# Batch 0's query projection as three single-pass products, the key bias added in copies, and the queues reordered

**Profiler page.** How to read it: one execution, slowest core, us unless ns; L and a number is a source line. 1 busy time by engine, 2 the same in 40 slices (tenths; PEclk the granted TensorE clock), 3 DMA queues, 4 the chain that set the end, 5 groups by cost and what they waited for, 6 DMA issues and landing times.

```text
span 158.6 us, 2923 instructions
## 1 busy us (share of the span) xinstructions
PE 151.7 (96%) x996; PEld 110.9 (70%) x996; DVE 114.9 (72%) x348; ACT 85.8 (54%) x164; POOL 56.2 (35%) x110
## 2 busy tenths in 40 slices
PE   7988999999999989999999999999999999999993
PEld 7835467666555736455574697898998886899892
DVE  0567978996498858795489589686688849972832
ACT  3167344882445539446884655745426658927400
POOL 3691160299300000440001857666057652360000
PEclk9999959999999999999999999999999999999999
DMA  5999643424100440000000000000000000002204
GB/s 150 360 345 230 111 105 81 151 66 104 28 4 0 99 99 2 4 2 0 0 2 4 0 0 4 0 0 0 4 0 0 2 4 0 0 0 70 68 0 132
DMA packets 7134, 8.86 MB, mean 56 GB/s; under 512 B 848, under 2 KB 5200, under 8 KB 6992
## 3 DMA queue, kind: packets, MB, share of 16 engines
q1 hardware_dynamic: 6976, 7.76, 18.2%
q0 software_dynamic: 144, 0.92, 2.5%
HBM read 5.27 MB, written 1.05 MB: 40 GB/s over the span
## 4 chain that ended last, share of the span: by engine, by line
PE 87%; SPq 4%; DVE 4%; issue 1%; DMA 1%; ACT 1%; POOL 0%; DVEq 0%; POOLq 0%
PE turn L629 13%; PE turn L593 8%; PE score L539 7%; PE exp L566 6%; PE score L629 5%; PE turn L709 3%; SPq L417 3%; PE exp L629 3%; PE exp L494 2%; PE exp L485 2%; DVE max L1222 2%; PE exp L480 2%; PE exp L454 2%; PE score L542 2%; PE exp L641 2%; PE score L703 2%
## 5 line engine op out<-in xcount | busy, mean ns | idle before, releaser
L1051 POOL TENSOR_SCALAR var_eps<-mean_var 128x4 f32<-128x4 f32 x16 | 3.7, 232 | 82.7 <-DVE mean_var L1125 82.5
L1222 DVE TENSOR_REDUCE max<-score 128x4 f32<-128x308 f32 x64 | 27.2, 470 | 4.7 <-PE score L539 3.0
L865 ACT ACTIVATE probs<-exp 128x512 f32<-128x512 f32 x40 | 22.7, 596 | 8.0 <-PE exp L568 7.7
L788 ACT ACTIVATE x_hat<-x_sb,minus_mean_rstd,rstd 128x128 f32<-128x128 f32 x46 | 19.4, 484 | 10.4 <-POOL minus_mean_rstd L1056 10.3
L539 PE MATMUL score<-k_stack,q_stack 96*128 96x320 f32 x64 | 22.3, 409 | 1.8 <-DMA q_stack<-lo 1.1
L566 PE MATMUL exp<-q_stack,k_stack 128*128 128x512 f32 x48 | 19.6, 453 | 0.0
L539 PEld LDWEIGHTS score<-k_stack,q_stack 96*128 96x128 f32 x64 | 12.2, 205 | 7.5 <-DVE max L1222 3.7
L1119 DVE BATCH_NORM_STATS2 bn_stats<-x_sb 128x6 f32<-128x128 f32 x64 | 14.6, 280 | 3.9 <-DMA x_sb<-in_x 3.7
L1054 POOL TENSOR_TENSOR rstd<-var_eps,minus_half 128x4 f32<-128x4 f32 x16 | 16.6, 1039 | 0.0
L593 PE MATMUL turn<-probs,v_block 128*32 128x512 f32 x128 | 15.6, 599 | 0.0
L1060 POOL TENSOR_SCALAR x_hat<-x_sb,mean_var,rstd 128x128 f32<-128x128 f32 x16 | 12.9, 807 | 0.0
(11 more groups left out here) (211 smaller groups left out, 327.8 us busy)
## 6 DMA issues: line engine op xcount, KB each, us to landing
q_stack<-hi SPq DMA_DIRECT2D x24, 64.0 KB, 2.0
late_sb<-in_late SPq DMA_DIRECT2D x1, 1395.5 KB, 9.8
x_sb<-in_x SPq DMA_DIRECT2D x4, 256.0 KB, 5.2
k_stack<-in_selector POOLq DMA_DIRECT2D x1, 896.0 KB, 10.7
q_stack<-lo SPq DMA_DIRECT2D x12, 64.0 KB, 2.0
out<-x_sb SPq DMA_DIRECT2D x3, 256.0 KB, 2.3
ints_sb<-in_ints SPq DMA_DIRECT2D x1, 576.0 KB, 5.4
masks_sb<-in_masks SPq DMA_DIRECT2D x1, 307.0 KB, 5.0
```

Of the source, the lines that this page charges most:

```text
L788: last = nc.scalar.activation(xh[:, b, t], xs[:, b, t], ACT.Identity, bias=shift[:, b, t:t + 1], scale=rstd[:, b, t:t + 1])
L865: nc.scalar.activation(pr[:, b % 2, c], M.bank(key)[:], ACT.Exp, scale=HD ** -0.5).then_inc(M.freed_sem(key), 1)
L1222: nc.vector.tensor_reduce(mx[:, b, t, HG * g:HG * g + HG], s_[:, :, 0:KV], AX.X, ALU.max).then_inc(M.freed_sem(key), 1)
```

**Old kernel.**

| what | before |
|---|---|
| time, median of 3 runs | 159.4 us (159.38 to 160.07) |
| profiled execution, own time | 160.4 us |
| its span | 158.6 us |
| PE busy | 151.7 us (96%) |
| DVE busy | 114.9 us (72%) |
| ACT busy | 85.8 us (54%) |
| POOL busy | 56.2 us (35%) |
| mean granted PE clock | 0.989 |

**Reference program.**

```python
def _L0_xattn_ref(query, key_value, Wq, bq, Wk, bk, Wv, bv, Wo, bo):
    Q = query @ Wq.T + bq
    K = key_value @ Wk.T + bk
    V = key_value @ Wv.T + bv
    ...
    scores = jnp.einsum('bhqd,bhkd->bhqk', Q, K) / np.sqrt(HEAD_DIM)
    scores = jnp.where(causal[None, None], scores, -jnp.inf)
    attn = jax.nn.softmax(scores, axis=-1)
    out = jnp.einsum('bhqk,bhkd->bhqd', attn, V)
    out = out.transpose(0, 2, 1, 3).reshape(B, SQ, D_MODEL)
    return out @ Wo.T + bo
...
x = x + _L0_xattn_ref(_layernorm(x, axis=-1), ctx_1024, ...)   # 16 heads, causal
x = x + _L0_ffn_ref(_layernorm(x, axis=-1), ...)               # 128 -> 512 -> 128, ternary weights
x = x + _L1_xattn_ref(_layernorm(x, axis=-1), ctx_1024, ...)   # one head
x = x + _L1_ffn_ref(_layernorm(x, axis=-1), ...)               # 128 -> 384 -> 128, gated
```

**Modification.**

- Batch 0's queries: the weight and the transposed x are each split into a high and a low part (a new copy on ACT and a new subtraction on DVE for each), and the four float32 products become twelve single-pass ones: high x high, low x high, high x low for each group. Groups are taken in pairs. The parts of the weight lie in the buffer of the later gate and up weights, so POOL's fill of that buffer waits for the last query product.
- The keys of batches 1 to 3: the two bias products are gone; the bias is added on ACT and DVE as they take the keys out of PSUM, each in two instructions rather than one.
- Batch 0's bias travels with the first load; its product no longer waits for the load of the key weights.
- The order of steps is changed in all queues, the banks of many steps are others (`ELSEWHERE`), and `STREAM` has other places: 36 extra products before, 32 after.

```diff
-FIRST = {"ident": P, "wq0x3": G * 96, "bq0x3": G}
-EARLY = {"wk0": G * 96, "bk0": 96, "headmask": HG, "ctx0": KV}
-NEXT = {"ctx": B * KV, "wq0": P, "bq0": 1}
+FIRST = {"ident": P, "wq0x3": G * 96, "bq0x3": G, "bk0": 96}
+EARLY = {"wk0": G * 96, "headmask": HG, "ctx0": KV}
+NEXT = {"ctx": B * KV, "wq0": P, "bq0": 1, "bk0x3": G}
...
         ("k0", 0), ("xT", 0, 0), ("q0", 0), ("q0", 1), ("q0", 2), ("q0", 3), ("s", 0, 0, 0), ("s", 0, 1, 0),
-        ("s", 0, 2, 0), ("s", 0, 3, 0), ("xT", 0, 1), ("s", 0, 0, 1), ("s", 0, 1, 1), ("s", 0, 2, 1), ("s", 0, 3, 1),
-        ("q", 1), ("k0", 1), ("s", 0, 0, 2), ("k0", 2), ("s", 0, 1, 2), ("s", 0, 2, 2), ("s", 0, 3, 2),
-        ("s", 0, 0, 3), ("s", 0, 1, 3), ("s", 0, 2, 3), ("s", 0, 3, 3), ("v0", 0), ("xT", 0, 2), ("m", 0), ("v0", 1),
-        ("p", 0, 0), ("q", 2), ("s", 1, 0, 0), ("p", 0, 1), ("s", 1, 0, 1), ("s", 1, 0, 2), ("s", 1, 0, 3),
+        ("s", 0, 2, 0), ("s", 0, 3, 0), ("xT", 0, 1), ("s", 0, 0, 1), ("s", 0, 1, 1), ("s", 0, 2, 1), ("k0", 1),
+        ("s", 0, 3, 1), ("q", 1), ("k0", 2), ("s", 0, 0, 2), ("s", 0, 1, 2), ("s", 0, 2, 2), ("s", 0, 3, 2),
+        ("s", 0, 0, 3), ("s", 0, 1, 3), ("s", 0, 2, 3), ("v0", 0), ("s", 0, 3, 3), ("xT", 0, 2), ("m", 0), ("v0", 1),
+        ("p", 0, 0), ("p", 0, 1), ("q", 2), ("s", 1, 0, 0), ("s", 1, 0, 1), ("s", 1, 0, 2), ("s", 1, 0, 3),
         ("p", 0, 2), ("s", 1, 1, 0), ("s", 1, 1, 1), ("p", 0, 3), ("s", 1, 1, 2), ("s", 1, 1, 3), ("s", 1, 2, 0),
-        ("p", 0, 4), ("s", 1, 2, 1), ("p", 0, 5), ("s", 1, 2, 2), ("s", 1, 2, 3), ("p", 0, 6), ("at", 0, 0, 0),
-        ("s", 1, 3, 0), ("s", 1, 3, 1), ("v0", 2), ("s", 1, 3, 2), ("p", 0, 7), ("s", 1, 3, 3), ("p", 0, 8),
-        ("at", 0, 0, 1), ("m", 1), ("p", 0, 9), ("v0", 3), ("s", 2, 0, 0), ("xT", 0, 3), ("p", 1, 0), ("s", 2, 0, 1),
...
-STREAM = {("m", 0): 6, ("s", 1, 2, 0): 1, ("p", 0, 7): 1, ("s", 1, 3, 3): 1, ("s", 3, 3, 2): 1,
-            ("xT", 1, 2): 1, ("sim", 2): 3, ("xT", 3, 0): 2, ("y", 2, 2, 0): 9, ("sim", 3): 5, ("gu", 0, 1): 4,
-            ("xT", 3, 1): 2}
+STREAM = {("s", 0, 1, 1): 4, ("s", 0, 1, 2): 3, ("s", 0, 1, 3): 2, ("m", 0): 7, ("s", 1, 0, 2): 1,
+            ("s", 1, 1, 2): 1, ("h", 0, 0): 1, ("pT", 2): 3, ("y", 2, 2, 0): 9, ("sim", 3): 1}
...
+        wq_hi, wq_lo = gu_w[:, 0:384], gu_w[:, 384:768]
...
-                nc.tensor.matmul(M.bank(key)[0:96, 0:gs * nb * KV].rearrange("p (g x) -> p g x", g=gs),
-                                 E["bk0"][0:G, :],
-                                 ident[0:G, g0:g0 + gs].unsqueeze(2).broadcast_to([G, gs, nb * KV]),
-                                 start=True, stop=False, skip_group_check=True)
+                if n == 0:
+                    nc.tensor.matmul(M.bank(key)[0:96, 0:gs * nb * KV].rearrange("p (g x) -> p g x", g=gs),
+                                     E["bk0"][0:G, :],
+                                     ident[0:G, g0:g0 + gs].unsqueeze(2).broadcast_to([G, gs, nb * KV]),
+                                     start=True, stop=False, skip_group_check=True)
+                    pe.wait_ge(early_in, 16)
                 for g in range(gs):
                     last = nc.tensor.matmul(o[:, g], E["wk0"][:, (g0 + g) * 96:(g0 + g + 1) * 96], src,
-                                            start=False, stop=g == gs - 1, skip_group_check=True)
+                                            start=n > 0, stop=n > 0 or g == gs - 1, skip_group_check=True)
                 last.then_inc(M.full_sem(key), 1)
 
             def queries0(g):
 
-                if g == 0:
-                    M.wait_taken(pe, ("xT", 0, 0))
-                M.claim(pe, ("q0", g))
-                nc.tensor.matmul(M.bank(("q0", g))[0:96, :], E["wq0x3"][:, g * 96:(g + 1) * 96], xt[:, 0],
-                                 start=True, stop=True).then_inc(M.full_sem(("q0", g)), 1)
+                def product(j, w, x, start=False, stop=False):
+                    return nc.tensor.matmul(M.bank(("q0", j))[0:96, :], w[:, j * 96:(j + 1) * 96], x[:, 0],
+                                            start=start, stop=stop)
+
+                if g % 2 == 0:
+                    if g == 0:
+                        pe.wait_ge(x0hi_done, 1)
+                        pe.wait_ge(wq0hi_done, 1)
+                        pe.wait_ge(wq0lo_done, 1)
+                    for j in (g, g + 1):
+                        M.claim(pe, ("q0", j))
+                        product(j, wq_hi, hi, start=True)
+                        product(j, wq_lo, hi)
+                    if g == 0:
+                        M.wait_taken(pe, ("xT", 0, 0))
+                product(g, wq_hi, lo, stop=True).then_inc(M.full_sem(("q0", g)), 1)
...
+            def x0_hi():
+                M.wait_full(act, ("xT", 0, 0))
+                nc.scalar.activation(hi[:, 0], M.bank(("xT", 0, 0))[:], ACT.Copy).then_inc(x0hi_done, 1)
+
...
-                nc.scalar.activation(k_all[:, at:at + w], M.bank(key)[0:96, 0:w], ACT.Copy).then_inc(khi_done, 1)
+                if n == 0:
+                    nc.scalar.activation(k_all[:, at:at + w], M.bank(key)[0:96, 0:w], ACT.Copy).then_inc(khi_done, 1)
+                    return
+                wg = REST * KV
+                act.wait_ge(next_in, 16)
+                for g in range(2):
+                    gg = 2 * (n - 1) + g
+                    last = nc.scalar.activation(k_all[:, at + g * wg:at + (g + 1) * wg],
+                                                M.bank(key)[0:96, g * wg:(g + 1) * wg], ACT.Identity,
+                                                bias=E["bk0x3"][0:96, gg:gg + 1])
+                last.then_inc(khi_done, 1)
...
+            act.wait_ge(first_in, 16)
+            nc.scalar.activation(wq_hi, E["wq0x3"], ACT.Copy).then_inc(wq0hi_done, 1)
             x_hat(0, 0)
             keys_hi(0)
-            copy_xT(0, 0)
+            x0_hi()
             place_keys_first(3)
             queries0_hi((0,))
             queries0_hi((1,))
             x_hat(0, 1)
             queries0_hi((2,))
+            act.wait_ge(late_in, 16)
             queries0_hi((3,))
             copy_xT(0, 1)
             q_hi(1)
             keys_hi(1)
+            keys_hi(2)
             x_hat(0, 2)
-            keys_hi(2)
...
+            M.wait_full(pool, ("q0", G - 1))
...
+            def wq0_lo():
+                dve.wait_ge(first_in, 16)
+                dve.wait_ge(wq0hi_done, 1)
+                nc.vector.tensor_tensor(wq_lo, E["wq0x3"], wq_hi.bitcast(F32), ALU.subtract).then_inc(wq0lo_done, 1)
+
+            def x0_lo():
+                dve.wait_ge(x0hi_done, 1)
+                nc.vector.tensor_tensor(lo[:, 0], M.bank(("xT", 0, 0))[:], hi[:, 0].bitcast(F32),
+                                        ALU.subtract).then_inc(M.freed_sem(("xT", 0, 0)), 1)
+
...
             def keys_lo(n):
 
                 dve.wait_ge(khi_done, n + 1)
+                if n:
+                    dve.wait_ge(next_in, 16)
                 w = (G if n == 0 else 2 * REST) * KV
                 at = 0 if n == 0 else G * KV + (n - 1) * w
                 mid = k_all[32:64, at:at + w]
-                nc.vector.tensor_tensor(mid, M.bank(("k0", n))[32:64, 0:w], mid.bitcast(F32),
-                                        ALU.subtract).then_inc(M.freed_sem(("k0", n)), 1)
+                if n == 0:
+                    nc.vector.tensor_tensor(mid, M.bank(("k0", n))[32:64, 0:w], mid.bitcast(F32),
+                                            ALU.subtract).then_inc(M.freed_sem(("k0", n)), 1)
+                    return
+                wg = REST * KV
+                for g in range(2):
+                    part_ = mid[:, g * wg:(g + 1) * wg]
+                    gg = 2 * (n - 1) + g
+                    last = nc.vector.scalar_tensor_tensor(part_, M.bank(("k0", n))[32:64, g * wg:(g + 1) * wg],
+                                                          E["bk0x3"][32:64, gg:gg + 1], part_.bitcast(F32),
+                                                          ALU.add, ALU.subtract)
+                last.then_inc(M.freed_sem(("k0", n)), 1)
 
...
             ln_stats(0, 0, 0)
             ln_stats(0, 0, 1)
+            wq0_lo()
             x_hat_tile(0, 0)
             ln_stats(0, 1, 0)
             ln_stats(0, 1, 1)
             keys_lo(0)
+            x0_lo()
             place_keys_first(range(3))
             queries0_lo(0)
             queries0_lo(1)
             maxima(0, 0, 0)
             maxima(0, 1, 0)
             maxima(0, 2, 0)
+            queries0_lo(2)
             maxima(0, 3, 0)
             maxima(0, 0, 1)
             maxima(0, 1, 1)
-            queries0_lo(2)
             ln_stats(0, 2, 0)
             maxima(0, 2, 1)
+            ln_stats(0, 2, 1)
             maxima(0, 3, 1)
-            ln_stats(0, 2, 1)
```

More of the change, by code:

```diff
@@ L209 @@
         "k1": SCORE, "kq": SCORE, "bq": SCORE, "v1": SCORE, "p": EXP, "k0": EXP, "q": EXP, "pT": EXP}
[L210 to L228, removed]
@@ new lines @@
```

(135 more changed lines are left out.)

**Outcome.**

| what | before | after |
|---|---|---|
| time, median of 20 executions | 159.42 us (159.20 to 161.75) | 159.14 us (157.77 to 162.51) |
| profiled execution, own time | 160.4 us | 160.33 us |
| its span | 158.6 us | 158.4 us |
| PE / DVE busy | 151.7 / 114.9 us | 148.1 / 115.6 us |
| mean granted PE clock in the profile | 0.989 | 0.978 |

What follows compares the result with a forecast made beforehand. TensorE (PE) was taken to set the pace where the change acts, VectorE close behind; 1.2 us from batch 0, 1.0 us from fewer extra products and 0.4 us from new order made 2.6 us off 159.4: 156.8 us, range 154.4 to 159.0.

Steps and rivals of the forecast that it cites:

- Taking away 1.9 us of bias products: Batch 0's stage: both bias products of the later keys, 0.94 us each on the chain, come off: 1.9 us less.
- Half a microsecond from the queries: Batch 0's query projections: twelve single-pass products, 2.8 us for 3.75 us, 1.0 us less, of which waits return perhaps half.
- 0.7 us won back from the clock: Second key step, 1.68 us against 0.95 us, partly at 1.2 GHz: less stalling and extra products may win back 0.7 us.
- 1.2 us charged for nine extra products between the scores: Batch 0's scores: nine extra products at 0.14 us each cost 1.2 us, set against the gains there.
- 1.4 us from the later orders and the list: Past batch 0's maxima: twelve fewer extra products win 1.0 us, the new order of batches 1 and 2 maybe 0.4 us.
- 1.2 us won by the time batch 0's maxima are done: Batch 0 as a whole: 3.1 us removed, less extra products and VectorE's added work, leaves 1.2 us won.
- The slower outcome that was thought possible: Late in the kernel PE idles, falls to 1.2 GHz for some 4 us; batch 0 gains under 1 us: 160.6 us; slower 0.08.

**Why the prediction was wrong.**

The kernel became 0.7% faster (ratio 0.9932, 0.9908 to 0.9955; the medians of all 20 executions are 159.42 and 159.14 us) where 156.8 us, 1.6% faster, was forecast with a range of 154.4 to 159.0 us. The direction was right, the size and its source were not.

**The main cause.** The gain comes from the new orders and banks and the changed list of extra products, not from the two changed computations. With both computations undone and only orders, banks and list kept, the kernel took 157.9 us, 1.3 us below the kernel before (159.2 us) and equal to the changed kernel where that kept its full clock of 2.4 GHz (158.0 us). Each computation change alone in the old order made it slower: a median of 160.9 us for the bias in the copies, 161.4 us for the single-pass queries. Much of that is lost clock; at an equal granted clock the losses are 0.2 us (160.5 against 160.3 us, at 0.989) and 0.9 us (160.06 against 159.2 us, a single execution at 1.00). What remains of the 1.3 us, 0.3 us by the medians, is what the lost clock left: the changed kernel kept 2.4 GHz throughout in 4 of 20 executions, the one with the computations undone in 8 of 10, the kernel before in 26 of 35. So the two computations won nothing at full clock and cost about 1.2 us of the median (159.14 against 157.92 us).

**Taking away 1.9 us of bias products: the step that failed.** The prediction put TensorE's products on the path that sets the end of batch 0, credited all 1.9 us, and, with VectorE "close behind", left some 0.5 us of its sum for VectorE's added work and wait. In the changed kernel the chain from 13.9 to 22.3 us is VectorE's queue: maxima, statistics, the low parts of queries and keys. Moving the bias into VectorE's copy lengthened that queue (the two instructions of a key step take 0.82 us, the one before them 0.63 us, twice over). The freed product time became idle time: with the bias change alone, TensorE waited 2.7 us for VectorE ahead of the scores (0.6 us before), and the turning of batch 0's maxima began 1.0 us later. The row that was read, VectorE busy 3.11 of 4 us, was a stretch in which TensorE ran at half clock for most of the time and VectorE waited for it; the stretches beside it in the kernel before have 3.83 and 3.60 us (the columns are the stretch, its length, and the busy time of PE, PEld, DVE, ACT and POOL, then the granted clock):

```profile
16.00:20.00 4.00, 4.00 (x13) 1.63 (x12) 3.83 (x14) 1.24 (x2) 0.75 (x3) 1.00 0.60 107
24.00:28.00 4.00, 3.73 (x30) 2.99 (x29) 3.60 (x12) 1.74 (x3) 0.00 (x0) 1.00 0.32 71
```

**Half a microsecond from the queries: wrong sign in the old order.** The twelve products were forecast at 2.8 us in place of 3.75 us, with half of the gain given back. They kept TensorE at work for 2.1 us and, after an idle time of 0.9 us, for 1.2 us more: 3.3 us, so the products themselves were already undersized by half a microsecond. The idle time is the larger miss: the second pair of groups must wait for a copy by ScalarE and one by VectorE (0.69 and 0.76 us) that free the first group's bank. From the end of the copy of x to the first score tile it took 4.18 us instead of 3.80 us with the query change alone, 0.4 us more where 0.5 us less was forecast. That kernel took 160.06 us in its one execution at full clock, 0.9 us more than before.

**0.7 us won back from the clock: it wasn't there, and the opposite came.** The trace of the kernel before shows four products at 1.68 us instead of 0.95 us, at a granted clock of 0.57. But that profiled execution took 160.4 us against a median of 159.4 us: it was one of the minority with such a stretch, and most executions of before had none to win back. The table of times before had both numbers. In the changed kernel TensorE waited 1.8 us for a score bank at 20.5 us and then ran at 0.50; with eleven more products filling that wait, and nothing else changed, the clock stayed at 1.00 and the time at 157.9 us (157.6 to 158.0). So in the changed kernel it is this idle time that lets the clock fall, at a price of 1.1 to 1.2 us of the median (159.14 against 157.91 and 158.0 us). It is not the only way down: in the kernel before the clock fell at about 20.5 us although TensorE had been busy for 4.00 of 4 us from 16 to 20 us and no wait for another engine since 10 us was longer than 0.3 us. What lets it fall there stays open. The Trainium skill ("TensorE: Matmul & The Clock Gate", section "A second HAM failure mode: psum-queue depth-cycling") describes frequent short idling between groups of products that cycle through PSUM banks, and a clock that swings between two levels; the changed kernel shows the levels (1.00 and 0.50), with a single wait of 1.8 us for a bank.

**1.2 us charged for nine extra products between the scores: also wrong.** Where they stand, the changed kernel's chain is VectorE's queue, and eleven products more in TensorE's wait behind them cost nothing; the nine themselves were not taken out in any run. The error went the other way and hid part of the ones above: without this charge the forecast would have been further off.

**1.4 us from the later orders and the list: right in sign, and too small.** The maxima of batches 0 and 3 are turned at these times, first in the kernel before (27.25 us, and four products that start from 72.6 to 72.9 us), then in the changed kernel with both computations undone (26.99 and 71.27 us):

```profile
27.25 0.66 PE turn L577 x4
...
L577 PE MATMUL exp<-first_sb,max_hi_lo x4: 272/273/300, 72.6 to 72.9; 128*128 128x128 f32 x4
```

```profile
26.99 0.66 PE L576 MATMUL score<-first_sb,max_hi_lo 128*128 128x128 f32 x4 [0.44 <-DVE max_hi_lo L1247]
71.27 0.63 PE L576 MATMUL score<-first_sb,max_hi_lo 128*128 128x128 f32 x4
```

That is 44.3 us with the new orders against 45.3 us; from there to the end of the span it is 84.9 us against 86.0 us. Together that is 2.1 us, where 0.4 + 1.0 us was forecast. The shorter list alone, from the second layer on in the kernel before, gave 0.6 us at full clock and not 1.0 us: part of the missing products turned into a wait for ScalarE, whose table load is 1.28 us on the chain of the changed kernel. That leaves some 1.5 us for the orders, against 0.4 us. The direction was right thanks to this term, the smallest of the sum, and not to what was expected of batch 0; so far it was luck.

**1.2 us won by the time batch 0's maxima are done: none of it came.** The new orders and list win only 1.3 us in all at full clock, so some 0.9 us of the 2.1 us must be lost in batch 0. This is an estimate, as no trace of the kernel before at full clock was taken. From the start of turning batch 0's maxima to its end that kernel needs 158.6 - 27.25 = 131.4 us, and its executions at full clock have spans of 157.4 us, so there the maxima would be turned from about 26.0 us. The kernel with the query change alone, traced at full clock, supports it: it needs 131.5 us for the same part. Against 26.0 us stand 27.0 us with the new orders alone and 26.7 us with the new computations too and TensorE's wait filled, so batch 0 lost 0.7 to 1.0 us. Which move in its order costs this stays open, and so does the share of each single move in the later orders.

**The slower outcome that was thought possible,** at 160.6 us, had TensorE idle and the clock fall late in the kernel. In the profiled execution it fell in batch 0, behind a wait that the change itself makes. The 9 executions that lost more of the clock (0.979 and less) did take 160.1 us and more.

**Ruled out:** ScalarE's new 2.08 us wait for a late load looked like a cause in the trace. With the wait put back to its old place the kernel took 157.8 to 158.1 us at full clock, as without that move, and TensorE's wait for a score bank was still 1.8 us.

**What to carry to other kernels.**

Before products are credited as a gain, follow the chain of the stage with them gone: where a second engine's queue is nearly full, as VectorE's here with 3.8 of 4 us, the saving turns into idle time, and idle time of TensorE can cost its clock. Filling the one long wait that a change creates can then be worth more than the saving itself: here it took the median from 159.1 to 157.9 us, while the two changed computations won nothing at full clock. And compare the profiled execution's own time with the median before reading a slow stretch of it as something every execution pays.

**What the runs showed of the hardware.**

- In the changed kernel one wait of TensorE of 1.8 us, between score products of a stage where it was busy for only 2.2 of 4 us, was followed by nearly 7 us at 1.2 GHz (granted clock 0.50 from 24 to 28 us, 0.80 and 0.84 in the 4 us on either side); the same kernel kept 2.4 GHz in 4 of 20 executions, and in 5 of 5 (one at 0.998) with the wait filled.
- The clock can also fall without such a wait: in the kernel before it was 0.57 from 20 to 24 us, behind 4 us in which TensorE was busy throughout.
- Execution times lie on steps: for the kernel before 159.2 us at clock 1.00, 160.2 us at 0.989, 161.7 us at 0.977.
- Half-clock time can cost less than its length suggests. In the kernel before a granted clock of 0.57 over 4 us is 1.7 us of clock lost, and four key products in it took 0.73 us longer; the executions at 0.989 took 1.0 us longer than those at 1.00 (160.2 against 159.2 us). That VectorE's queue, nearly full in this stage, hid the rest is likely and not shown.
